# The high half of the experts' second hidden chunk is made by VectorE's cast instead of a second Gelu on ScalarE

## The edit

ScalarE's second Gelu of chunk 1 goes. VectorE copies `hf` of chunk 1 into `fbh` with rounding, right after its low part of chunk 0. The semaphore `hi1`, now counted by VectorE, starts without its initial credit; TensorE's up product of chunk 1 no longer waits for it, and the wait for a store (`pk_half`) ahead of GpSimd's first low part goes, since VectorE has the same wait.

```diff
@@ TensorE
                     pe.wait_ge(*after("gelu_done", 3 * (E * t + e) - 1 + c if e else 3 * E * t))
-                    if c:
-                        pe.wait_ge(*after("hi1", E * t + e))
@@
                     if c == 1 and e == E - 1:
-                        pe.wait_ge(*after("hi1", E * t + e + 1))
+                        pe.wait_ge(S["hi1"], E * t + e + 1)
@@ ScalarE
                         A.activation(hf[:, 1, :], bank[5][:, :], ACT.Gelu).then_inc(S["gelu_done"], 1)
-                        A.activation(fbh[:, s + 1, :], bank[5][:, :], ACT.Gelu).then_inc(S["hi1"], 1)
                         act.wait_ge(S["gbp_done"], k + 1)
@@ GpSimd
-                        pool.wait_ge(*after("hi1", k + 1))
-                        if e == 0 and isinstance(m, int) and m in (0, 1):
-                            pool.wait_ge(S["pk_half"], 16 * (m + 1))
+                        pool.wait_ge(S["hi1"], k + 1)
                         sh, sl = high_slot(e) + 1, low_slot(e) + 1
@@ VectorE
                         tt(fbl[:, sl, :], hf[:, 0, :], f32(fbh[:, sh, :]), ALU.subtract).then_inc(S["lo0"], 1)
+                        dve.wait_ge(*after("gelu_done", 3 * k + 3))
+                        V.tensor_copy(fbh[:, sh + 1, :], hf[:, 1, :]).then_inc(S["hi1"], 1)
```

More of the change, by code:

```diff
@@ L211, in build @@
         START = """turn_done turn_ready x_ready os_done s_ready o_copied x1 d2
-            dn_done hi1 lo0 lo1 gelu_done yg_ready acc_ready gb_ready w3_done gt_ready rs3 d3 lg_ready mix_act
+            dn_done lo0 lo1 gelu_done yg_ready acc_ready gb_ready w3_done gt_ready rs3 d3 lg_ready mix_act
             hst_ready out_stored fa_ready h1_done h2_done fb_ready x4 o_ready rs4 d4 x3_ready
@@ L475, in project @@
                         pe.wait_ge(*after("gelu_done", 3 * E))
-                        pe.wait_ge(*after("hi1", E))
                 elif t != LEAD + 1:
@@ L787, in tails @@
                     pe.wait_ge(*after("gelu_done", 3 * E * last))
-                    pe.wait_ge(*after("hi1", E * last))
                     glu(f, 0)
```

## What the kernel has to compute

```python
logits = tokens @ router_w.T
topv, topi = jax.lax.top_k(logits, 2)
gate = zeros.at[rows, topi].add(softmax(topv))
for e in range(8):
    h = jax.nn.gelu(tokens @ w1[e].T, approximate=False)   # 128 -> 256
    y = h @ w2[e].T                                        # 256 -> 128
    out = out + gate[:, e:e + 1] * y
```

## Baseline

| what | value |
|---|---|
| median of the runs | 823.46 us |
| profiled execution, its own time | 823.46 us |
| its span in the profile | 821.7 us |
| TensorE busy (PE) | 763.8 us, 93% |
| VectorE busy (DVE) | 576.2 us, 70% |
| ScalarE busy (ACT) | 531.4 us, 65% |
| GpSimd busy (POOL) | 485.8 us, 59% |

### Profiler output for the unedited kernel

How to read it: one execution, slowest core, us unless ns; L and a number is a source line. 1 busy time by engine, 2 the same in 40 slices (tenths; PEclk the granted TensorE clock), 3 DMA queues, 4 the chain that set the end, 5 groups by cost and what they waited for, 6 DMA issues and landing times.

```text
span 821.7 us, 11530 instructions
## 1 busy us (share of the span) xinstructions
PE 763.8 (93%) x3556; PEld 590.0 (72%) x3556; DVE 576.2 (70%) x1156; ACT 531.4 (65%) x863; POOL 485.8 (59%) x503
## 2 busy tenths in 40 slices
PE   4999789798969999999989999999999999999996
PEld 3778577686547777777777778767877786777775
DVE  4687866779569767786778677677677767766553
ACT  3778444465855675568557765775677567778763
POOL 0049678479947766787676356533745474276353
PEclk9999797879989999999999999999999999999999
DMA  4035241630320120012003100300030000000000
GB/s 141 14 107 163 79 140 39 182 101 1 90 65 27 38 53 2 1 47 57 1 1 87 44 0 1 77 26 0 0 77 26 0 0 13 1 1 14 0 14 13
DMA packets 37902, 35.79 MB, mean 44 GB/s; under 512 B 1632, under 2 KB 30816, under 8 KB 37856
## 3 DMA queue, kind: packets, MB, share of 16 engines
q1 hardware_dynamic: 37856, 35.22, 15.1%
HBM read 21.85 MB, written 13.37 MB: 43 GB/s over the span
## 4 chain that ended last, share of the span: by engine, by line
PE 66%; DVE 11%; POOL 10%; ACT 5%; issue 5%; DMA 2%; SPq 0%; DVEq 0%; ACTq 0%; POOLq 0%
PE bank L444 66%; POOL fbl L1325 3%; POOL acc L1333 3%; POOL tmp L1265 1%; POOL tpm L1268 1%; DMA pack<-pk 1%; DVE m L1629 1%; POOL texp L1292 1%; DVE pk L1418 1%; DMA xs<-in_xh 1%; DVE x L1565 1%; DVE fbl L1772 1%; DVE sexp L1582 1%; DVE spread L1574 1%; DVE x3h L1789 1%
## 5 line engine op out<-in xcount | busy, mean ns | idle before, releaser
L1325 POOL TENSOR_TENSOR fbl<-hf,fbh 128x512 fp32r<-128x512 f32 x64 | 87.1, 1361 | 53.3 <-ACT fbh L1119 52.7
L1265 POOL TENSOR_TENSOR tmp<-apm,tpm 128x31 f32<-128x31 f32 (+15 forms) x124 | 73.8, 595 | 55.2 <-DVE apm L1450 41.6
L1772 DVE TENSOR_TENSOR fbl<-hf,fbh 128x512 fp32r<-128x512 f32 x64 | 62.8, 982 | 51.6 <-ACT fbh L1113 51.6
L1107 ACT ACTIVATE hf<-bank 128x512 f32<-128x512 f32 x64 | 38.3, 599 | 92.8 <-PE bank L444 79.5
L1268 POOL TENSOR_TENSOR tpm<-tpm,tmp 128x31 f32<-128x31 f32 (+15 forms) x124 | 76.2, 615 | 9.7
L1364 POOL TENSOR_TENSOR fbl<-hf,fbh 128x512 fp32r<-128x512 f32 x28 | 37.0, 1323 | 72.3 <-DVE fbh L1825 72.3
L1333 POOL TENSOR_TENSOR acc<-acc,yg 128x512 f32<-128x512 f32 x48 | 68.4, 1424 | 16.4 <-DVE yg L1592 16.4
L444 PE MATMUL bank<-fal,wfh 128*128 128x512 f32 x160 | 67.7, 423 | 0.0
L444 PE MATMUL bank<-fbl,wmh 128*128 128x512 f32 x128 | 58.0, 453 | 5.6 <-POOL fbl L1325 3.4
L444 PE MATMUL bank<-fah,wfh 128*128 128x512 f32 x160 | 62.6, 391 | 0.0
L444 PE MATMUL bank<-fah,wfl 128*128 128x512 f32 x160 | 62.4, 390 | 0.0
(11 more groups left out here) (244 smaller groups left out, 2228.8 us busy)
## 6 DMA issues: line engine op xcount, KB each, us to landing
pk<-pack SPq DMA_DIRECT2D x7, 1280.0 KB, 7.2
pack<-pk SPq DMA_DIRECT2D x5, 1280.0 KB, 7.2
ws<-in_wf SPq DMA_DIRECT2D x11, 256.0 KB, 3.0
pack<-pk SPq DMA_DIRECT2D x4, 640.0 KB, 4.5
xs<-in_xh SPq DMA_DIRECT2D x8, 262.0 KB, 2.7
xt<-in_xh SPq DMA_DIRECT2D x8, 262.0 KB, 3.0
ws<-in_wm SPq DMA_DIRECT2D x8, 256.0 KB, 3.5
tt<-ttp SPq DMA_DIRECT2D x4, 512.0 KB, 4.3
```

Source lines behind the costliest of these rows:

```text
L1107: A.activation(hf[:, 0, :], bank[4][:, :], ACT.Gelu).then_inc(S["gelu_done"], 1)
L1265: G.tensor_tensor(m, a, r, ALU.mult).then_inc(S["t_mul"], 1)
L1325: G.tensor_tensor(fbl[:, sl, :], hf[:, 1, :], f32(fbh[:, sh, :]), ALU.subtract)\
L1772: tt(fbl[:, sl, :], hf[:, 0, :], f32(fbh[:, sh, :]), ALU.subtract).then_inc(S["lo0"], 1)
```

## Forecast, written ahead of the run

The prediction took TensorE to set the pace in the dense steps, with GpSimd nearly as full at 340 us. It summed 0 from ScalarE and 1 to 4 us from GpSimd's lateness: 823.5 + 2.5 = 826.0 us, range 821.5 to 832.5.

## On the chip

Change in run time: +0.97%.

The changed kernel takes 830.38 us in the median of 7 runs (829.28 to 833.64), the kernel before 823.27 us beside it (821.14 to 826.63). The ratio is 1.0097, with a 95% interval of 1.0076 to 1.0118: slower by about 1%. The profiled execution took 832.25 us, and its span is 830.2 us against 821.7.

What follows compares the result with a forecast made beforehand.

Steps and rivals of the forecast that it cites:

- the likeliest of its three outcomes: Whole kernel: a time within 0.5% of the kernel before, chance 0.53, against 0.12 for faster and 0.35 for slower.
- ScalarE's time is not on the path, so taking it away returns about nothing: Dense steps: removing 64 activations, some 39 us of ScalarE, returns about 0; TensorE's second up product may start 0.6 us sooner.
- VectorE has 11 to 12 us of idle time in each stretch of 40 us: Dense stretches at 340 and 500 us: VectorE idles about 11 to 12 us in each; casts add 45 to 56 us overall.
- What can cost is the later high part, through GpSimd's low part: Tiles where GpSimd also solves the inverse: later high part delays GpSimd's low part, for which TensorE already waits 3.4 us; 1 to 4 us.
- The cast slows a GpSimd that it overlaps: Tiles with the inverse: 0.1 to 0.3 us for each of some 24 steps, 2 to 7 us, about half reaching TensorE.
- In a steady tile nothing reaches the end: A tile's last expert: GpSimd's low part starts near 520.5 instead of 519.69, ends near 521.8; TensorE wants it about 522.8.
- The way to the other side: Every step: gate and state copies 0.5 us sooner, TensorE's some 50 us of waits shrink a tenth, 818.5 us; faster by over 0.5%: 0.12.

## Looking back

### Why the range held and the reasons did not

The measured 830.38 us lies inside the forecast range of 821.5 to 832.5, but 4.4 us above the predicted 826.0: the forecast loss was 2.5 us and the measured one 7.1. Most of it came by ways that the prediction had not named, and the likeliest of its three outcomes, a time within 0.5%, did not come. That the range held owes more to its width than to the reasons.

**The main cause.** The kernel lost 7.1 us (823.27 to 830.38) because 64 casts, 63.3 us in all, went to VectorE, and in two stretches there was no room for them. The first is tiles 0 to 2, tile 0 above all. There VectorE also splits weights that are used later, and in a stretch of tile 0 it was busy 15.72 of 16.10 us before the change and 18.69 of 19.10 after it. TensorE's waits for VectorE's results of the woven-in delta steps (the spread tile and `a`) grew by 3.4 us in tile 0, where 3.7 us were lost. With ScalarE's second Gelu put back in tiles 0 to 3 and in the last, and the casts kept in tiles 4 to 6, the kernel took 823.97 us against 822.10 before, and that stretch was 16.10 us again. The second stretch is the last tile, where the cast must wait out GpSimd's sum, and GpSimd's next low part the cast (see below). With ScalarE's Gelu put back there alone the kernel took 829.04 us, 2.60 less than a kernel on the same chip that kept all casts (and differed from the changed one by a second buffer, which left the step as it was). In both stretches much of the cast's time is that clash: it takes 0.41 us undisturbed and 0.99 in the mean.

**ScalarE's time is not on the path, so taking it away returns about nothing**: right. ScalarE got 30 us freer (531.4 to 501.2), and its wait for TensorE ahead of chunk 0's Gelu grew from 79.5 to 111.5 us.

**VectorE has 11 to 12 us of idle time in each stretch of 40 us**: this is the step that failed. The two stretches of 40 us, at 340 and 500 us, were right for themselves, but they were taken for all tiles, and 40 us mix experts with tails. The 16 us of tile 0 that mattered had 0.4 us of idle VectorE. The size was low as well: 45 to 56 us of casts were expected, and they took 63.3. The Trainium skill's page "Perfetto Trace Analysis", section "Optimization Strategy", says that a kernel may have several regimes whose most-contended engine differs; the trace agrees, with VectorE at 98% in that window against 70% over the kernel before.

**What can cost is the later high part, through GpSimd's low part**: wrong for the first tiles. TensorE's waits for GpSimd's low part fell from 3.4 to 2.9 us, while those for VectorE's spread tile, a part of the delta steps, rose from 2.0 to 5.6. With the second Gelu kept, the high part as early as before and a cast of another array added on VectorE, tile 0 lost 4.1 us all the same. That VectorE's time is what costs in tile 0 rests on the stretch of 16 us, on TensorE's waits, on this kernel and on the one with the casts in tiles 4 to 6 alone. Nor did it help to move the cast behind the delta work: the kernel took 846.11 us against 822.90 before, and VectorE was busy 24.24 of 24.70 us in tile 0. But there the casts took only 0.68 us in the mean, and VectorE's busy time in all was that of the changed kernel (625.6 and 626.0 us), so the further loss is not VectorE's time. TensorE's waits for the gated product and GpSimd's low part grew, so the step that the prediction feared is real where the high part is late enough; in the change itself it was not. How tile 1's 1.2 us and tile 2's 0.5 us divide among its waits was not taken apart.

**"The cast slows a GpSimd that it overlaps", by 0.1 to 0.3 us, in the early tiles, where GpSimd also solves a triangular inverse**: the clash is real, but was looked for in the wrong tiles and on one side only. Over the kernel GpSimd's low part became shorter (1361 to 1292 ns in the mean) and its sum longer (1424 to 1514). The side that pays is VectorE: all 40 new casts that took over 0.6 us ended 0.28 or 0.29 us after the end of a GpSimd instruction. The cast takes 0.41 us alone and 1.26 us beside GpSimd's sum in the last tile. There GpSimd runs low part, sum, low part: 1.25 us, 1.74, and 0.36 from the sum's end until the cast is done and the next low part starts, 3.36 us an expert against TensorE's 2.97. Before, it was busy 2.78 of these 2.97 us, so it had 0.2 us of room in a step. A second buffer for Gelu, which took Gelu's wait away, left the step at 3.35 us. The sum cut to half its columns brought it to 2.97, with the cast at 0.41 us, and the kernel to 827.91 us, 5.0 over the one before. The Trainium skill's page "SBUF — State Buffer", section "Who interferes with whom", says that a VectorE cast in a two-port mode and a GpSimd instruction exclude each other for the whole instruction, and that the loser blocks. The trace agrees: started 0.77 or 0.51 us after the sum, the cast ended 0.29 or 0.28 us after the sum's end.

**"In a steady tile nothing reaches the end"**: near. The last expert of the middle tile that the prediction had read came out with the gated product 0.05 us late. Tiles 4 to 6 lost 0.5 to 0.6 us together. The cast of that expert took 1.52 us, not the 0.8 or so that was reckoned, and GpSimd's low part came 1.2 us later, not 0.8; TensorE still did not wait for it.

**The way to the other side**, TensorE's waits shrinking because ScalarE's copies run 0.5 us sooner, did not happen. In tiles 4 to 6 only one wait shrank, by about 0.65 us a tile, and for another reason (below).

### What to carry to other kernels

Before work moves from one engine to another, look at the receiver's busy time in windows of one loop step or a few, above all in the first and last iterations, where other work is woven in or missing; a share over 40 us, let alone over the kernel, hides a full stretch of 16 us. Price a VectorE cast from SBUF to SBUF by whether GpSimd runs beside it (0.41 us alone and up to 1.52 beside it here), and ask which of them a third instruction waits for. Look at GpSimd's room too, not only at the receiver's: in the last tile VectorE had 1 us to spare in each step and GpSimd 0.2, and GpSimd's was the one that counted. A free instruction put beside is not a safe stand-in for a dependent one, as the dependence also decides what it meets.

### What the runs showed that was not expected

- A cast of x3 at the start of each middle tile took 1.40 us before, beside GpSimd's low part, and 0.43 after, because that low part now waits for the new cast. TensorE's wait for the delta output behind it fell from 0.79 to 0.16 us, a gain of about 0.65 us a tile, which the rest of the tile gave back. The group of this cast, from the kernel before (ns: least, median, most):

```profile
L1789 DVE CAST x3h<-x x7: 429/1401/1410, 248.7 to 725.9; 128x512 fp32r<-128x512 f32 x7
```

and from the changed kernel:

```profile
L1784 DVE CAST x3h<-x x7: 426/426/428, 250.9 to 731.7; 128x512 fp32r<-128x512 f32 x7
```

- The same instruction costs by what runs beside it on either side. In the changed kernel the new cast ran from 410 to 1523 ns with a median of 1246, and GpSimd's sum from 1270 to 1760. A cast that meets GpSimd is done 0.28 or 0.29 us after the GpSimd instruction, whenever it began: the three in the stretch of tile 0, beside GpSimd's steps of the inverse and one sum, took 0.79, 1.52 and 0.93 us and all ended so.
- Moving the cast behind some 1.6 us of delta work on its own engine made the kernel 23.2 us slower than the one before, where the change itself costs 7 to 9. TensorE's waits for the gated product grew from 2.8 to 9.0 us, although the casts took 43.5 us in place of 63.3; how the rest came about was not taken apart.
- TensorE's granted clock fell to the lower level, 1.2 of 2.4 GHz, for about 3.4 us in tile 3 of two profiles, that of the changed kernel and that with two buffers for Gelu. The fall began about 1.8 us after the end of a wait of 1.35 us for GpSimd's low part. The profiles with the last tile back on ScalarE and with the half sum had the same wait and no fall, and so did the kernel before. The fall cost 1.4 to 1.5 us of the span there and is no part of the change's cost. Like falls of 3.4 us lay in tile 1 with the cast of another array beside, and in tiles 0 and 3 with the cast behind the delta work. What decides it stays open.
